# Value rounds in pairs, two adds and two ones rounds per head group, units in another order

## What was changed

Value rounds 0 and 1, and 2 and 3, now stand together; four projection pieces stand in the probability phase, six between the maximum tiles, four before and two after the transposition, in every group. The units of the later groups are in the order key, query, self value, self key, and four pieces go ahead of group 0. In groups 0 to 2 GpSimd makes two adds (block 0 with 1, block 2 with 3) and not the third (0 with 2), and TensorE sums both results with a ones round each, after the last maximum tile, with the self scores behind them. The negated maximum is taken once per group and not per tile. The first half of the query's evacuation no longer waits for the self scores, and the order of ScalarE's, VectorE's and GpSimd's work follows. The next element's T blocks are loaded and split sooner.

```diff
@@ -54,7 +54,7 @@
 UNITS_L0 = C
 UNITS_BODY = 9 * C
 U_L1, U_L0 = 0, 6 * C
-U_Q, U_K, U_KSELF, U_VSELF, U_V = (4, 12, 16, 20), (5, 13, 17, 21), (6, 14, 18, 22), (11, 15, 19, 23), (7, 8, 9, 10)
+U_Q, U_K, U_KSELF, U_VSELF, U_V = (4, 13, 17, 21), (5, 12, 16, 20), (6, 15, 19, 23), (11, 14, 18, 22), (7, 8, 9, 10)
 U_FILL = 11
 TILES = 2 * C
 
@@ -151,7 +151,7 @@
         rowsT_ready, rows_in, last_row_in = sem("rowsT_ready"), sem("rows_in"), sem("last_row_in")
         selw_ready, wb_ready, u_ready = sem("selw_ready"), sem("wb_ready"), sem("u_ready")
         sp_ready, probs_ready, probs_used = sem("sp_ready"), sem("probs_ready"), sem("probs_used")
-        pair_ready, rest_ready, all_ready = sem("pair_ready"), sem("rest_ready"), sem("all_ready")
+        pair_ready, rest_ready = sem("pair_ready"), sem("rest_ready")
         dn_ready, ln_ready, recip_ready = sem("dn_ready"), sem("ln_ready"), sem("recip_ready")
         num_ready, norm_ready, at_hi, at_lo = sem("num_ready"), sem("norm_ready"), sem("at_hi"), sem("at_lo")
         wo_kept, wo_in = sem("wo_kept"), sem("wo_in")
@@ -323,10 +323,10 @@
                         load_t(i + 1, kc, used, value + kc + 1)
                 fill(i, 2)
                 fill_k(i, 2)
-                fill(i, 3)
                 if not last:
                     for kc in range(2):
                         load_t(i + 1, kc, xb_lo, C * (i + 1) + kc + 1)
+                fill(i, 3)
                 fill_k(i, 3)
                 if at_start(i):
                     sp.wait_ge(wo_kept, 32)
@@ -438,13 +438,13 @@
                 if g == 0:
                     pe.wait_ge(sq_lo, C * i + kc + 1)
                 chunk(U_Q[g], kc, lambda h: wq_s[:, h, kc, cols(g)], lambda h: ts_s[:, h, kc],
-                      ((x2_part, C * i + 3), (v_ready, C * i + 4), (prod_ready, G * i + 2), (prod_ready, G * i + 3))[g])
+                      ((x2_part, C * i + 3), (vself_ready, G * i + 1), (prod_ready, G * i + 2), (prod_ready, G * i + 3))[g])
 
             def key(i, g, kc):
                 if g == 0:
                     pe.wait_ge(x2_lo, C * i + kc + 1)
                 chunk(U_K[g], kc, lambda h: wk_s[:, h, kc, cols(g)], lambda h: x2_s[:, h, kc],
-                      ((x2_part, C * i + 4), (vself_ready, G * i + 1), (vself_ready, G * i + 2), (vself_ready, G * i + 3))[g])
+                      ((x2_part, C * i + 4), (v_ready, C * i + 4), (vself_ready, G * i + 2), (vself_ready, G * i + 3))[g])
 
             def self_key(i, g, kc):
                 chunk(U_KSELF[g], kc, lambda h: wk_s[:, h, kc, cols(g)], lambda h: ts_s[:, h, kc],
@@ -471,8 +471,10 @@
                     self_key(i, U_KSELF.index(unit), kc)
                 elif unit in U_VSELF:
                     self_value(i, U_VSELF.index(unit), kc)
-                elif not last:
-                    l0(i + 1, unit - U_L0, kc, ((prod_ready, vself_ready)[(unit - U_L0) % 2], G * i + 4))
+                elif last:
+                    l2_out(i, last, kc % 2, kc // 2)
+                else:
+                    l0(i + 1, unit - U_L0, kc, ((vself_ready, prod_ready)[(unit - U_L0) % 2], G * i + 4))
 
             def l2_out(i, last, m, kc):
                 if m == 0:
@@ -482,7 +484,7 @@
 
                 chunk(U_L0 + m, kc, lambda h: wo_s[:, h, kc, cols(m)], lambda h: at_s[:, h, kc],
                       (probs_ready, TILES * G * (i + 1)) if m >= 2 else
-                      ((prod_ready, vself_ready)[m], G * i + 4) if last else (x1_sum, C * (i + 1) + m + 3),
+                      ((vself_ready, prod_ready)[m], G * i + 4) if last else (x1_sum, C * (i + 1) + m + 3),
                       sc[m - 2][:, 0] if m >= 2 else None)
 
             def l3(i, m, kc):
@@ -649,8 +651,10 @@
                 def sums(g):
 
                     if g < G - 1:
-                        pe.wait_ge(all_ready, (G - 1) * i + g + 1)
-                        add_up(g, 0, True)
+                        pe.wait_ge(pair_ready, G * i + g + 1)
+                        add_up(g, 0, False)
+                        pe.wait_ge(rest_ready, (G - 1) * i + g + 1)
+                        add_up(g, 2, True)
                     else:
                         add_up(g, 2, False)
                         add_up(g, 3, False)
@@ -659,43 +663,46 @@
 
 
 
-                shares = (((1, 2, 1, 2, 1, 1, 1), 4, 2, 0, 1), ((1, 2, 1, 2, 1, 1, 0), 4, 2, 1, 1),
-                          ((1, 2, 1, 2, 1, 1, 0), 4, 2, 1, 1), ((1, 1, 1, 1, 0, 0, 0), 0, 0, 0, 0)) if last else (
-                          ((1, 2, 1, 2, 1, 1, 1), 5, 2, 1, 0), ((1, 2, 1, 2, 1, 1, 0), 4, 2, 1, 1),
-                          ((1, 2, 1, 1, 1, 2, 0), 4, 2, 1, 4), ((1, 2, 1, 2, 1, 1, 0), 4, 2, 1, 1))
+
+                usual = ((1, 1, 1, 1, 1, 1, 0), 0, 4, 2, (1, 1, 1, 1))
+                closing = ((0, 0, 0, 0, 0, 0, 0), 0, 0, 0, (1, 1, 1, 1))
+                shares = (usual, usual, usual, closing if last else usual)
+                beside_next(C)
                 for g in range(G):
-                    between, tail, behind, first, close = shares[g]
+                    between, tail, ahead, behind, within = shares[g]
                     max_tile(g, 0)
                     for t in range(1, TILES):
                         beside_next(between[t - 1])
-                        if t == 1:
-                            self_scores(g)
-                            if g:
-                                begin_sums(g - 1)
-                        if t == TILES - 1 and g:
-                            sums(g - 1)
+                        if t == 3 and g:
+                            begin_sums(g - 1)
                         max_tile(g, t)
                     beside_next(tail)
+                    if g:
+                        sums(g - 1)
+                    self_scores(g)
+                    beside_next(ahead)
                     transpose_rows(g)
                     beside_next(behind)
                     prob_tile(g, 0)
                     prob_tile(g, 1)
-                    beside_next(first)
+                    beside_next(within[0])
                     prob_tile(g, 2)
+                    beside_next(within[1])
                     prob_tile(g, 3)
+                    prob_tile(g, 4)
+                    beside_next(within[2])
+                    prob_tile(g, 5)
                     weigh(g, 0)
-                    prob_tile(g, 4)
-                    prob_tile(g, 5)
                     weigh(g, 1)
                     prob_tile(g, 6)
+                    prob_tile(g, 7)
                     spread_self(g)
-                    prob_tile(g, 7)
+                    beside_next(within[3])
                     weigh(g, 2)
-                    beside_next(close)
                     weigh(g, 3)
 
                 for m in range(2):
-                    for kc in range(C - 1):
+                    for kc in range(2 if last else 0, C - 1):
                         l2_out(i, last, m, kc)
                     if m == 0:
                         begin_sums(G - 1)
@@ -726,14 +733,16 @@
                 act.wait_ge(raw_in[slot], 16 * count)
                 act.activation(dst, raw[:, slot], ACT.Copy).then_inc(ready, 1)
 
-            def project_q(i, g):
+            def project_q_hi(i, g):
                 if at_start(i) and g == 0:
                     act.wait_ge(bias_ready, 2)
                 act.wait_ge(gemm_ready, units(i) + U_Q[g] + 1)
-                wait(act, ss_ready, G * i + g)
                 wait_stacked(act, qst_in, q_filled, i, g)
                 act.activation(q_hi[:, :], gb[U_Q[g] % 2][:, :], ACT.Identity, bias=bcol[:, BQ, g:g + 1], scale=SCALE
                                ).then_inc(qhi_ready, 1)
+
+            def project_q(i, g):
+                wait(act, ss_ready, G * i + g)
                 act.activation(q_f[:, :], gb[U_Q[g] % 2][:, :], ACT.Identity, bias=bcol[:, BQ, g:g + 1], scale=SCALE
                                ).then_inc(q_ready, 1)
 
@@ -849,6 +858,7 @@
                         x2_block(m)
                         if 0 < m < C - 1:
                             x2_keep(m - 1)
+                project_q_hi(i, 0)
                 project_q(i, 0)
                 project_k(i, 0)
                 if not at_start(i):
@@ -861,34 +871,38 @@
                 for m in range(C):
                     values(i, m)
 
+                self_values(i, 0)
+
                 for g in range(G):
                     if g < G - 1:
-                        self_values(i, g)
+                        project_k(i, g + 1)
+                        if g == 1 and not last:
+                            x_hi_block(i + 1, 0)
+                            x_hi_block(i + 1, 1)
+                        project_q_hi(i, g + 1)
+                    elif not last:
+                        x_hi_block(i + 1, 2)
+                        x1_next_block(i + 1, 0)
+                    if g:
+                        reciprocal(i, g - 1)
+                    self_weight(i, g)
+                    if g < G - 1:
```

(91 more changed lines are left out.)

## What the kernel has to compute

```python
x = x + T[steps - 1] @ x
x = x + (x @ W1[subject].T + b1[subject])
q = (seq2 + b_self) @ Wq + bq                      # seq2: the side input, 512 x 512
k = concat([x + b_prev, seq2 + b_self]) @ Wk + bk
v = concat([x, seq2]) @ Wv + bv
# 16 heads of 32: scores over the 512 keys of x (masked by length), and one self score per query
w = softmax(concat([q @ k_prev.T * SCALE, (q * k_self).sum(-1) * SCALE], -1))
x = x + ((w[..., :-1] @ v_prev + w[..., -1:] * v_self) @ Wo + bo)
x = x + (x @ W3[cat] + b3[cat])
```

## Where the time went without the edit

| | kernel before |
|---|---|
| median of 3 runs | 1393.97 us (1392.8 to 1394.52) |
| profiled execution: time, span | 1393.15 us, 1391.3 us |
| TensorE matmul busy (PE) | 1345.9 us, 97% |
| VectorE busy (DVE) | 791.6 us, 57% |
| ScalarE busy (ACT) | 583.7 us, 42% |
| GpSimd busy (POOL) | 567.9 us, 41% |
| granted TensorE clock, mean | 0.998 of full speed |
| the chain of waits that ended last: PE, DVE, ACT, issue | 75%, 10%, 8%, 5% |

### Profiler output for the unedited kernel

The page is one execution under the profiler, slowest core; times in us unless marked ns, Lnnn a source line. Parts: engine busy times, 40 slices in busy tenths (PEclk is TensorE's granted clock), DMA queues, the critical chain, the costliest instruction groups (busy, mean ns, idle before and its releaser), DMA issues.

```text
span 1391.3 us, 18808 instructions
## 1 busy us (share of the span) xinstructions
PE 1345.9 (97%) x6368; PEld 897.5 (65%) x6368; DVE 791.6 (57%) x1243; ACT 583.7 (42%) x855; POOL 567.9 (41%) x240
## 2 busy tenths in 40 slices
PE   6999999999999999999999999999999999999988
PEld 5666568655785557756587565866658666586645
DVE  4376644666445665456654576546764467536653
ACT  4344542454325434254443544434443344523442
POOL 4145450455404644046340663316623265323532
PEclk9999999999999999999999999999999999999999
DMA  6565433653347522565236562363633537243440
GB/s 204 123 146 80 132 113 47 105 81 119 106 59 107 93 98 98 74 94 115 73 108 80 79 151 71 90 87 56 151 106 71 83 45 166 91 77 48 61 121 31
DMA packets 68889, 133.66 MB, mean 96 GB/s; under 512 B 10911, under 2 KB 11039, under 8 KB 66480
## 3 DMA queue, kind: packets, MB, share of 16 engines
q1 hardware_dynamic: 68856, 133.24, 46.6%
HBM read 72.34 MB, written 10.54 MB: 60 GB/s over the span
## 4 chain that ended last, share of the span: by engine, by line
PE 75%; DVE 10%; ACT 8%; issue 5%; POOL 2%; DMA 0%; SPq 0%; ACTq 0%; DVEq 0%
PE gb L407 16%; PE gb L408 15%; PE gb L409 15%; PE sc L564 7%; DVE mx L1089 7%; PE pv L620 7%; PE sc L580 6%; ACT probs L783 6%; PE ms L638 3%; PE pv L590 2%; PE sc L407 1%; ACT at_s L795 1%; PE sc L408 1%; PE sc L409 1%; POOL probs L945 1%
## 5 line engine op out<-in xcount | busy, mean ns | idle before, releaser
L945 POOL TENSOR_TENSOR probs<-probs 128x2048 f32<-128x2048 f32 x80 | 368.5, 4616 | 372.1 <-PE pv L620 370.3
L1089 DVE TENSOR_REDUCE mx<-sc 128x2 f32<-128x1024 f32 x256 | 313.5, 1224 | 132.7 <-PE sc L564 129.8
L783 ACT ACTIVATE probs<-sc 128x1024 f32<-128x1024 f32 x256 | 246.6, 1024 | 41.0 <-PE sc L580 41.0
L580 PE MATMUL sc<-qst,kst 101*128 101x512 f32 x512 | 173.7, 434 | 14.2 <-ACT probs L783 9.2
L564 PE MATMUL sc<-kst,qst 97*128 97x512 f32 x512 | 171.4, 416 | 1.2 <-DVE mx L1089 1.1
L580 PEld LDWEIGHTS sc<-qst,kst 101*128 101x128 f32 x512 | 82.8, 190 | 121.2 <-ACT probs L783 101.4
L942 POOL TENSOR_TENSOR q_lo<-q_f,q_hi 128x512 fp32r<-128x512 f32 x24 | 30.8, 1283 | 299.4 <-ACT q_f L737 299.1
L620 PE MATMUL pv<-probs,v_sb 128*32 128x512 f32 x1024 | 137.2, 608 | 2.8 <-ACT probs L783 2.8
L564 PEld LDWEIGHTS sc<-kst,qst 97*128 97x128 f32 x512 | 88.1, 188 | 68.8 <-issue 28.7
L929 POOL TENSOR_TENSOR qst<-raw,kst 128x512 fp32r<-128x512 f32 x32 | 41.7, 1323 | 119.3 <-ACT kst L727 119.3
L752 ACT ACTIVATE vself<-gb 128x512 f32<-128x512 f32 x32 | 19.1, 598 | 163.4 <-PE gb L409 163.4
(11 more groups left out here) (156 smaller groups left out, 2851.9 us busy)
## 6 DMA issues: line engine op xcount, KB each, us to landing
qst<-q_hi SPq DMA_DIRECT2D x64, 256.0 KB
kst<-k_hi SPq DMA_DIRECT2D x64, 256.0 KB
ts_s<-wo_parts SPq DMA_DIRECT2D x16, 1024.0 KB, 6.0
raw<-in_w_blk SPq DMA_DIRECT2D x36, 256.0 KB, 2.7
raw<-in_Tt SPq DMA_DIRECT2D x32, 256.0 KB, 5.4
qst<-q_lo SPq DMA_DIRECT2D x32, 256.0 KB
kst<-k_lo SPq DMA_DIRECT2D x32, 256.0 KB
out_t<-xres SPq DMA_DIRECT2D x32, 256.0 KB, 2.0
```

Of the source, the lines that this page charges most:

```text
L580: mm = pe.matmul(sc[t % 2][:, j], kst[0:K_ALL, slot, h0 + j, cols(c)], qst[0:K_ALL, slot, h0 + j, :], start=True, stop=True)
L783: act.activation(probs[:, t // 2, 2 * (t % 2):2 * (t % 2) + 2], sc[t % 2][:, :, :], ACT.Exp).then_inc(probs_ready, 1)
L945: pool.tensor_tensor(probs[:, c], probs[:, c], probs[:, other], ALU.add).then_inc(ready, 1)
L1089: dve.tensor_reduce(mx[:, c, h0:h0 + 2], sc[t % 2][:, :, :], AX.X, ALU.max).then_inc(red_ready, 1)
```

## Forecast, written ahead of the run

TensorE, busy for 97% of the span, was taken to bound the kernel. The terms 20.6 - 17 - 25 + 13 + 3 summed to -5 us, so 1394 would become 1388 us, range 1372 to 1404.

## Measured

Change in run time: +2.6%.

The changed kernel takes 1429.98 us (median, 1428.41 to 1431.39), beside 1394.24 us for the kernel before on the same chip: ratio 1.0258, 95% interval 1.024 to 1.0276. It is slower by 36 us.

What follows compares the result with a forecast made beforehand.

Steps and rivals of the forecast that it cites:

- 17 and 25 saved: Value rounds in 8 runs per element, not 15: -17 us; four projection pieces filling probability-phase stalls: -25 us.
- 13 and 3 lost: Thinner maximum phase, last tile waiting some 0.4 us: +13 us; lone begin-sums and moved self scores: perhaps +3 us.
- The second ones round: TensorE, three groups per element: two ones rounds in place of one, 24 more at 0.86 us, +20.6 us.
- the new unit order ... should leave TensorE's path unchanged: Projection unit order, with vanished narrow VectorE operations and earlier T loads: expected to leave TensorE's path unchanged.
- the maximum phase, put at +13 us: Six pieces between eight maximum tiles, a VectorE maximum taking 1.22 us: last tile waits some 0.4 us, +13 us.
- The other side of the forecast: Probability phase only briefly ScalarE-limited: filling gives 10 us, not 25; maxima wait costs full 13; 1404 us; slower 0.31.

Runs made afterwards that it cites:

- the first run with the self chain first: Changed kernel with the self exponential before query evacuation and reciprocal on ScalarE, rows spread before the previous group's normalisation on ScalarE and VectorE; 1469.63 us.
- all three edits: Changed kernel with the self chain first (normalising the previous group after probability tile 1), the keys' stack first and the third GpSimd add back; 1421.32 us, ratio 1.0166.

## Looking back

### Why the prediction was wrong

The forecast was 1388 us from 1394; it came to 1430, 36 us slower. The main cause: the change puts two costs on TensorE's order, a second ones round in three groups of each element and a late start of group 1, and its gains are used up by waits that it makes elsewhere. Undoing just the two costs, the keys' stack first in the transfer queue and the third GpSimd add back, brought the kernel to 1393.8 us, the time of before (ratio 0.999, 0.9978 to 1.0003). Alone they gave 14.5 and 19.8 us. The first cost was in the forecast, so two steps make up the miss of some 41 us: the late keys (14.5 us), and a net gain of 26 us (17 and 25 saved, 13 and 3 lost) of which nothing came.

- **The second ones round: right.** Forecast +20.6 us from the length of one more round in a run (0.86 us x 24). With the third add back the time fell by 19.8 us. GpSimd, at 32% busy, had the time for that add.
- **The first step that failed: "the new unit order ... should leave TensorE's path unchanged".** The order makes keys ready before queries, but the transfer queue still sends queries first. In the element shown the low keys landed 9.33 us after their issue, and group 1 started 2.1 us late in the median of the elements. Keys first took 14.5 us off. The units had been followed through TensorE and not through the queue that carries their results.
- **The second step that failed: the maximum phase, put at +13 us and with nothing for the transposition.** The gain in the probability phase was right in size: forecast 17 + 25 us, and by the trace 53 more pieces fit into phases that are 2 us shorter, 39 us. But the pieces taken from the maximum phase had been covering VectorE's and ScalarE's work. Fewer pieces there, self scores and sums at its end, and the query unit finished only two pieces before the transposition put eight ScalarE operations (5.0 us) in one row before the first exponential. The named waits at the transposition went from 4.7 to 19.5 us, those for maxima from 1.1 to 10.0. The phases of maxima and transposition are as long as before with 57 us of pieces fewer in them; 21 us of that is the second ones rounds, 24 are these waits, and the rest has no named wait.
- **Taking the wait at the transposition away gained nothing.** With the self exponential first on ScalarE that wait fell to 1.2 us, and 24.7 us of waiting for exponentials stood in its place; the kernel took 1434.1 us. With two pieces moved back among the maxima group 1 lasted 28.47 us, beside 28.66. Four arrangements of the same work gave group 1 28.5 to 29.6 us where the clock was full. The kernel before took 27.42 us with one ones round less, some 28.3 with it. So moving two pieces from one phase to another gained 0.2 us in group 1 (0.4, 27.62 beside 27.99, with the two costs undone). That ScalarE's and VectorE's queues together set this length is argued; it is shown for these arrangements, not for every one.
- **The clock: not in the forecast.** The mean granted clock of the profiled executions was 0.998 before and 0.992 after, 3 and 11 us of the spans, so up to 8 of the 36 us. The share is not sure: other executions of the kernel before stood at 0.991 to 0.997, which makes it nearer 4. It is also no cost of its own beside the two above: with both undone the mean was 0.992 still, at the time of before. There nearly all of the loss lies in the first 50 and the last 60 us, and from 100 to 1330 us the clock was full.
- **A wait can cost twice.** The two stretches at the lower level in mid-kernel begin 1.5 and 0.6 us after a late start of group 1 (617.3 and 792.3 us). With the third add alone put back the late starts remain, and two such stretches begin 1.4 and 1.6 us after one; with the keys first, alone or with the add, there are no late starts and no stretch in mid-kernel. In the worst runs the stretches follow other waits: with the self chain first and both costs undone, one came in each of seven elements, right behind waits of 0.7 and up to 0.8 us for VectorE and the late third add, and the mean fell to 0.977, 33 us. Most waits of that length bring no stretch, so which do stays open.
- **The other side of the forecast** (1404 us at worst) had the right direction with too few terms: it let the filling fail and not the transfers.

No part of the change was tried on the kernel before by itself. That pairing the value rounds is worth nothing alone is argued, not shown, from the probability phase with two pieces: 10.68 us before, and 10.60 with the rounds in pairs. Both lengths hold waits for ScalarE, which would hide a gain.

### What to carry to other kernels

When the units of a projection change places, follow each result through every queue behind it, the transfer queue first: what is ready sooner must also be sent sooner, and what is late must not stand in front. Work taken from a phase that looks full takes away the cover of the other engines' chains there; count the operations that one in-order engine has between the last input and the first result, and compare that with what TensorE still has to do. An add on an engine with time to spare is cheaper than one more round on the engine that sets the end, as long as it is done in time: in the tighter order with the self chain first, the same add came 0.8 us late in seven elements.

### What the runs showed of the hardware

- A 5x512 copy on VectorE takes 0.42 us alone; before the change none of the 64 overlapped a GpSimd operation. In the changed kernel 24 begin during a GpSimd subtraction of 1.3 us, and in the first run with the self chain first another 24 do. All 48 end 0.28 us after the end of the GpSimd operation, and take 0.48 to 0.65 us in the one kernel and 1.04 to 1.54 in the other, by how early they began. The Trainium skill, "SBUF — State Buffer", section "Who interferes with whom", says that a cast can use VectorE's second port pair, which it shares with GpSimd, and that whichever of the two issues first then has the pair for its whole instruction while the other is blocked. The traces agree: 16 copies that began first kept their 0.42 us, and ten GpSimd operations that began 0.28 to 0.30 us before the end of such a copy took 1.42 to 1.44 us for 1.29.
- Value and ones rounds cost by the run: sixteen matmuls of 32 columns, four side by side (two rounds), last 1.92 us and eight 1.06, so the second round of a run costs 0.86 us, as the forecast had it from the ones rounds.
- The granted clock fell to 1.2 GHz from 2.4 (0.5 of full speed) for single stretches, few in some kernels and one per element in others. In the changed kernel the windows from 600 to 640 and from 760 to 800 us stood at 0.96; with all three edits a window of 8 us stood at 0.57 while TensorE was busy in all of it, just after waits of 0.71 and 0.78 us.
